# A transformer layer: the per-pair softmax offset of the attention computed during the pair before

## The edit

The squares, norms, maxima, scaling and broadcast for pair j+1 are issued during pair j: all four projections of the next pair in quarter 0 (at steps 0, 4, 8 and 12, in pair 0 at 2, 6, 10 and 14), the q norms at steps 1 and 3 of quarter 1, the k norms at steps 1 and 3 of quarter 2, the broadcast at step 1 of quarter 3. Pair 0's own chain stays ahead of the loop. The norm matmul has a column of ones in place of a two-column selector, so the norms are those of both heads together, and the offset comes from them; the maximum over the two heads, with its transpose and reduction, is gone. The three fences have a cell each in place of one in common. The order on VectorE is: the side work of a quarter, then the copies of `ps_aE` and `ps_aO`.

```diff
@@ -492,22 +476,131 @@
 
                 def emit_qk_tail(v, j):
                     v.wait_ge(s_xe, xu["xe"])
+                    if j >= 1:
+                        v.wait_ge(s_qk, j)
                     v.wait_ge(s_v, n["v"])
-                    v.tensor_copy(fence, k_sb[0:1, j * S: j * S + 1]).then_inc(s_qk, 1)
+                    v.tensor_copy(fence_qk, k_sb[0:1, j * S: j * S + 1]).then_inc(s_qk, 1)
                     if j >= 1:
                         v.wait_ge(s_pe, pe_knrm[j - 1])
                     s2q_val[j] = vop(v, "tensor_mul", q2buf,
                                      q_sb[:, j * S:(j + 1) * S],
                                      q_sb[:, j * S:(j + 1) * S])
 
+                def emit_norm(t, j, th, sval):
+                    t.wait_ge(s_v, sval)
+                    pe_use_slot(t)
+                    ins = None
+                    for nn in range(2):
+                        ins = t.matmul(
+                            ps_x[0:1, nn * 512:(nn + 1) * 512], onescol_bf,
+                            q2buf[:, th * 1024 + nn * 512: th * 1024 + (nn + 1) * 512],
+                            start=True, stop=True)
+                    ins.then_inc(s_pe, 1)
+                    n["pe"] += 1
+                    xu["n"] += 1
+                    return n["pe"]
+
+                def v_reduce(v, pe_val, col):
+                    v.wait_ge(s_pe, pe_val)
+                    v.wait_ge(s_xe, xu["xe"])
+                    v.wait_ge(s_v, n["v"])
+                    v.reduce_max(crow[0:1, col:col + 1], ps_x[0:1, 0:1024],
+                                 axis=AX.X).then_inc(s_xe, 1)
+                    xu["xe"] += 1
+
+                def emit_crep_T(t, j):
+                    t.wait_ge(s_v, cscale_val[j])
+                    pe_use_slot(t)
+                    t.matmul(ps_x[:, 0:1], ones_sb, crow[0:1, 4:5],
+                             start=True, stop=True).then_inc(s_pe, 1)
+                    n["pe"] += 1
+                    xu["n"] += 1
+                    pe_crep[j] = n["pe"]
+
+                def emit_cneg_V(v, j):
+                    v.wait_ge(s_pe, pe_crep[j])
+                    v.wait_ge(s_xe, xu["xe"])
+                    v.wait_ge(s_v, n["v"])
+                    v.tensor_copy(cneg[:, j:j + 1],
+                                  ps_x[:, 0:1]).then_inc(s_xe, 1)
+                    xu["xe"] += 1
+                    v.wait_ge(s_xe, xu["xe"])
+                    if j >= 1:
+                        v.wait_ge(s_cg, j)
+                    v.wait_ge(s_v, n["v"])
+                    v.tensor_copy(fence_cg, cneg[0:1, j:j + 1]).then_inc(s_cg, 1)
+
+                qn_pe = {}
+                kn_pe = {}
+                cscale_val = [None] * (NPAIR + 1)
+
+                def c_qn_V(v, j):
+                    v_reduce(v, qn_pe[(j, 0)], 9)
+                    v_reduce(v, qn_pe[(j, 1)], 10)
+                    v.wait_ge(s_xe, xu["xe"])
+                    vop(v, "tensor_max", crow[0:1, 5:6],
+                        crow[0:1, 9:10], crow[0:1, 10:11])
+                    v.wait_ge(s_pe, qn_pe[(j, 1)])
+                    s2k_val[j] = vop(v, "tensor_mul", q2buf,
+                                     k_sb[:, j * S:(j + 1) * S],
+                                     k_sb[:, j * S:(j + 1) * S])
+
+                def c_kn_V(v, j):
+                    v_reduce(v, kn_pe[(j, 0)], 9)
+                    v_reduce(v, kn_pe[(j, 1)], 10)
+                    v.wait_ge(s_xe, xu["xe"])
+                    vop(v, "tensor_max", crow[0:1, 6:7],
+                        crow[0:1, 9:10], crow[0:1, 10:11])
+                    if j >= 1:
+                        v.wait_ge(s_pe, pe_crep[j - 1])
+                    vop(v, "tensor_add", crow[0:1, 4:5],
+                        crow[0:1, 5:6], crow[0:1, 6:7])
+                    cscale_val[j] = vop(v, "tensor_scalar_mul", crow[0:1, 4:5],
+                                        crow[0:1, 4:5], -0.505)
...
+                @blk.tensor
+                def _(t):
+                    qn_pe[(0, 0)] = emit_norm(t, 0, 0, s2q_val[0])
+                    qn_pe[(0, 1)] = emit_norm(t, 0, 1, s2q_val[0])
+
+                @blk.vector
+                def _(v):
+                    c_qn_V(v, 0)
+
+                @blk.tensor
+                def _(t):
+                    kn_pe[(0, 0)] = emit_norm(t, 0, 0, s2k_val[0])
+                    kn_pe[(0, 1)] = emit_norm(t, 0, 1, s2k_val[0])
+                    pe_knrm[0] = n["pe"]
+
+                @blk.vector
+                def _(v):
+                    c_kn_V(v, 0)
+
+                @blk.tensor
+                def _(t):
+                    emit_crep_T(t, 0)
+
+                @blk.vector
+                def _(v):
+                    emit_cneg_V(v, 0)
+
                 for j in range(NPAIR):
                     I0 = 4 * j
+                    jn = j + 1
+                    have_next = jn < NPAIR
...
+                    for qq in range(4):
+                        I = I0 + qq
+
                         @blk.tensor
-                        def _(t, j=j, hh=hh):
+                        def _(t, j=j, qq=qq, I=I, jn=jn, have_next=have_next):
+                            side = {}
+                            if qq == 0 and have_next:
+                                ppos = (2, 6, 10, 14) if j == 0 else (0, 4, 8, 12)
+                                for gi, (w, hh) in enumerate(
+                                        (("q", 0), ("q", 1), ("k", 0), ("k", 1))):
+                                    side.setdefault(ppos[gi], []).append(
+                                        ("proj", jn, w, hh))
+                                if j == 0:
+                                    for c in range(TC):
+                                        side.setdefault(c, []).insert(0, ("v", c))
+                            elif qq == 1 and have_next:
+                                side[1] = [("qn", jn, 0)]
+                                side[3] = [("qn", jn, 1)]
+                            elif qq == 2 and have_next:
+                                side[1] = [("kn", jn, 0)]
+                                side[3] = [("kn", jn, 1)]
+                            elif qq == 3 and have_next:
+                                side[1] = [("cr", jn)]
...
                             for c in range(TC):
+                                for item in side.get(c, ()):
+                                    kind = item[0]
+                                    if kind == "v":
                                         emit_vchunk(t, item[1])
+                                    elif kind == "proj":
+                                        emit_proj(t, item[1], item[2], item[3])
+                                    elif kind == "qn":
+                                        qn_pe[(item[1], item[2])] = emit_norm(
+                                            t, item[1], item[2], s2q_val[item[1]])
+                                    elif kind == "kn":
+                                        kn_pe[(item[1], item[2])] = emit_norm(
+                                            t, item[1], item[2], s2k_val[item[1]])
+                                        if item[2] == 1:
+                                            pe_knrm[item[1]] = n["pe"]
                                     else:
+                                        emit_crep_T(t, item[1])
                                 emit_scores(t, I, c)
                                 if c >= 2:
                                     emit_att(t, I, c - 2)
                             emit_att(t, I, TC - 2)
                             emit_att(t, I, TC - 1)
 
+                        @blk.vector
+                        def _(v, j=j, qq=qq, I=I, jn=jn, have_next=have_next):
+                            if qq == 0:
+                                if j == 0:
+                                    ppos = {2: ("q", 0), 6: ("q", 1),
+                                            10: ("k", 0), 14: ("k", 1)}
+                                    for c in range(TC):
+                                        v.wait_ge(s_pe, vch_pe[c])
+                                        v.wait_ge(s_v, n["v"])
+                                        v.tensor_add(
+                                            vt3[:, c * 16:(c + 1) * 16, 0:64],
+                                            ps_x[:].rearrange("p (h e) -> p h e", e=64),
+                                            bvrep_sb.rearrange("p (h e) -> p h e", e=64)
+                                        ).then_inc(s_xe, 1)
+                                        xu["xe"] += 1
+                                        v.wait_ge(s_xe, xu["xe"])
+                                        if c >= 1:
+                                            v.wait_ge(s_vt, c)
+                                        v.wait_ge(s_v, n["v"])
+                                        v.tensor_copy(
+                                            fence_vt,
```

(129 more changed lines are left out.)

## What the kernel has to compute

```python
q = jnp.einsum('bsd,hde->bhse', x, wq) + bq      # x: (8, 2048, 1024), 16 heads of 64
k = jnp.einsum('bsd,hde->bhse', x, wk) + bk
v = jnp.einsum('bsd,hde->bhse', x, wv) + bv
scores = jax.nn.softmax(jnp.einsum('bhse,bhte->bhst', q, k) * scale, axis=-1)
att = jnp.einsum('bhst,bhte->bhse', scores, v)
...
x = x + _L0_attn_ref(_layernorm(x, axis=-1), ...)
x = x + _L0_ffn_ref(_layernorm(x, axis=-1), ...)   # five linear layers, 1024 and 4096 wide
return x
```

## The kernel as it stood

| what | us |
|---|---|
| the two timed runs | 4029.77 and 4507.14 |
| the profiled execution, its own time | 4025.57 |
| its span (core 7, the slowest; the cores span 4010.1 to 4024.0) | 4024.0 |
| PE busy | 3420.9 (85%) |
| ACT busy | 805.1 (20%) |
| DVE busy | 480.3 (12%) |

### One profiled run, no edit

The page is one execution under the profiler, slowest core; times in us unless marked ns, Lnnn a source line. Parts: engine busy times, 40 slices in busy tenths (PEclk is TensorE's granted clock), DMA queues, the critical chain, the costliest instruction groups (busy, mean ns, idle before and its releaser), DMA issues.

```text
span 4024.0 us, 35685 instructions; the slowest of 8 cores (4010.1 to 4024.0 us)
## 1 busy us (share of the span) xinstructions
PE 3420.9 (85%) x14716; PEld 1387.2 (34%) x14716; DVE 480.3 (12%) x461; ACT 805.1 (20%) x741; POOL 151.8 (4%) x291
## 2 busy tenths in 40 slices
PE   2377776776868658889999999998889999999999
PEld 0122221211213223334444444443334444444444
DVE  0522122222113230300000000000120000000000
ACT  1015555555660112000000000002100000000000
POOL 0000000000000001100000000001110000000000
PEclk9598778877886879999999999999999999999999
DMA  6000000000101314444444444454444444444445
GB/s 147 0 1 1 1 1 1 1 1 1 22 1 43 130 29 63 63 76 74 78 80 74 73 78 80 73 126 89 63 69 73 77 80 73 74 78 80 74 74 141
DMA packets 49790, 237.47 MB, mean 59 GB/s; under 512 B 7953, under 2 KB 8018, under 8 KB 28514
## 3 DMA queue, kind: packets, MB, share of 16 engines
q0 software_dynamic: 40320, 193.04, 28.1%
q1 hardware_dynamic: 9314, 42.15, 3.0%
HBM read 411.20 MB, written 16.78 MB: 106 GB/s over the span
## 4 chain that ended last, share of the span: by engine, by line
PE 57%; DMA 5%; issue 1%; ACT 1%; DVE 0%; POOLq 0%; ACTq 0%; DVEq 0%
PE ps_f L1031 57%; DMA wb<-w 4%; ACT hbufA L1051 1%; DMA wb<-h 0%; DVE hbufB L1067 0%; DVE ostg L1078 0%; ACT hbufB L1051 0%; POOLq L1001 0%; ACTq L1047 0%; DVEq L1065 0%; DVEq L1064 0%; DVEq L1077 0%; DVEq L1075 0%
## 5 line engine op out<-in xcount | busy, mean ns | idle before, releaser
L1031 PE MATMUL ps_f<-hbufB,wb 128*128 128x512 bf16 x5120 | 1110.2, 380 | 15.4 <-DMA wb<-h 12.5
L1031 PE MATMUL ps_f<-hbufA,wb 128*128 128x512 bf16 x4096 | 884.4, 379 | 2.9 <-ACT hbufA L1051 2.9
L1031 PEld LDWEIGHTS ps_f<-hbufB,wb 128*128 128x128 bf16 x5120 | 501.8, 98 | 623.8 <-issue 23.3
L737 ACT ACTIVATE pbuf<-ps_sc,cneg 128x1024 bf16<-128x1024 f32 x512 | 531.2, 1128 | 262.6 <-PE ps_sc L444 262.3
L1031 PEld LDWEIGHTS ps_f<-hbufA,wb 128*128 128x128 bf16 x4096 | 400.6, 98 | 486.7 <-issue 3.9
L1031 PE MATMUL ps_f<-act_bf,wb 128*128 128x512 bf16 x2048 | 457.2, 380 | 123.9 <-DMA wb<-w 56.1
L1031 PEld LDWEIGHTS ps_f<-act_bf,wb 128*128 128x128 bf16 x2048 | 193.4, 97 | 388.8 <-issue 174.9
L1078 DVE SCALAR_TENSOR_TENSOR ostg<-ps_f,s_sb,x2rb 128x1024 f32<-128x1024 f32 x16 | 20.5, 1284 | 1992.7 <-PE ps_f L1031 1992.7
L444 PE MATMUL ps_sc<-q_sb,k_sb 64*128 64x512 bf16 x1024 | 213.2, 418 | 52.2 <-ACT pbuf L737 38.6
L464 PE MATMUL ps_aE<-pbuf,vt_sb 128*65 128x512 bf16 x512 | 223.2, 436 | 37.2 <-DVE q_sb L707 22.4
L1051 ACT ACTIVATE hbufB<-ps_f,sh_sb 128x1024 bf16<-128x1024 f32 x64 | 71.3, 1114 | 816.0 <-PE ps_f L1031 816.0
(11 more groups left out here) (100 smaller groups left out, 1025.4 us busy)
## 6 DMA issues: line engine op xcount, KB each, us to landing
wb<-h POOLq DMA_DIRECT2D x128, 1024.0 KB, 8.4
wb<-w POOLq DMA_DIRECT2D x128, 256.0 KB, 4.0
wb<-w POOLq DMA_DIRECT2D x16, 1024.0 KB, 9.1
xrb<-xst SPq DMA_DIRECT2D x8, 1024.0 KB, 4.6
x2hbm<-x2buf SPq DMA_DIRECT2D x8, 1024.0 KB, 15.2
x2rb<-x2hbm SPq DMA_DIRECT2D x16, 512.0 KB, 9.5
out_fm<-ostg SPq DMA_DIRECT2D x16, 512.0 KB, 8.9
wqld<-wq POOLq DMA_DIRECT2D x1, 2048.0 KB, 16.7
```

The lines of the kernel that those rows point to most:

```text
L737: sc.activation(pbuf[:, (c % 4) * 1024:(c % 4) * 1024 + 1024], ps_sc[:, (c % 2) * 1024:(c % 2) * 1024 + 1024], AF.Exp, bias=cneg[:, j:j + ...
L1031: ins = t.matmul(ps_f[:, (i % 2) * 1024 + nn * 512:(i % 2) * 1024 + (nn + 1) * 512], wb[i % 2][:, k * 128:(k + 1) * 128], rhs[:, k * rstri ...
```

## On the chip

New time over old: 0.9622, so faster.

The changed kernel takes 0.9622 of the time of the kernel before, with a 95% interval of 0.9591 to 0.9652: 4030.1 us before, so about 3878 us, 152 us less. Some executions of every kernel here, before too, had one die at a lower granted clock and took longer; they are in the median of all 11 executions, 3892.79 us, and not in the ratio. The forecast was 3888 us.

The account below looks back on a forecast made before the run. The prediction took the serial chain at each head pair's end, where ScalarE waits, to lie on the path. 161 - 14 - 21 - 5 + 17 = 138 us off 4025.57 us gave 3888 us, range 3845 to 3950.

Parts of the forecast that it names:

- The chain leaves the path in seven places, 161 us: Attention loop, ends of head pairs: seven of eight serial chains leave the path, 22.95 us each, 161 us saved.
- The copies at a pair's end stay, 14 us: Pair ends in the attention loop: the copies remain, costing some 2 us a pair, 14 us in all.
- The interleaved norms cost 3 us a pair, 21 us: TensorE's queue between scores: norm matmuls, the second two waiting for a reduction, cost 3 us a pair, 21 in all.
- Four projections directly behind value chunks in pair 0, 5 us: Pair 0: four projections directly follow value chunks and wait for their evacuation, costing some 5 us.
- The clock behind the gap gives back 17 us: Scores behind each gap: the lower granted clock there costs about 2.5 us a pair, so 17 us are gained.
- The way to the other side, stalls of TensorE's in-order queue that give all 23 us a pair back: Norms and packed projections stall behind VectorE, starving ScalarE: nearly all 23 us a pair return, 4035 us; within 2%, chance 0.13.
- The later stages untouched: Stages after the attention loop: the change leaves them untouched.

## Afterwards

### Why the prediction was right, and where its sum was off

The main cause is the one forecast. Before, ScalarE, which has 540 us of work in the attention loop, waited 160.8 us at the heads of seven head pairs for a serial chain of norms, reductions and a broadcast. The change runs that chain during the pair before, and the wait fell to 29.1 us. With the chain alone put back between the pairs, everything else as changed, the loop took 942.1 us instead of 816.5, so the chain's position carries 126 of the loop's 158.5 us (975.0 before), net of what the moved chain costs. The forecast was 138 us less in all, and the measured ratio of 0.9622 is 152 us less. That the sum came this near is in part luck: it left out one gain of some 31 us and put another some 15 us too high. The waits below are ScalarE's, summed over its timeline on the profiled core.

- **The chain leaves the path in seven places, 161 us: right.** The wait for the offset's fence is gone from ScalarE. In the kernel with the chain put back it waits 175.1 us at the heads (a projection stands there too); in the changed one 29.1 us.

- **The copies at a pair's end stay, 14 us: somewhat too high.** After the change ScalarE idles 4.65 us at six heads, where the next pair's first projection stands, and 1.20 us at the last one, where none does. So the boundary costs 1.2 us a pair, 8.4 us in all, and the projection 3.45 us at each of six heads. Within a pair a projection holds ScalarE 3.01 us, so moving six of them to the heads cost 2.6 us.

- **The interleaved norms cost 3 us a pair, 21 us: right.** With the chain of pairs 1 to 7 left out the loop took 795.2 us, 21.3 us less. The cost is more than TensorE's time in the norm matmuls: the second norm waits 0.65 us for the reduction of the first, as both use the one PSUM buffer `ps_x`, and where the scores behind it ran at the lower clock ScalarE idled 2.79 us. At the twelve such places of pairs 1 to 6 it waited 32.0 us, and 14.7 without the norms.

- **Four projections directly behind value chunks in pair 0, 5 us: near.** The stretch of pair 0 grew from 165.45 to 172.92 us, 7.5 us, and holds pair 1's norms too. Its waits grew from 85.2 to 92.5 us, and without the interleaved norms to 88.9, so 3.7 us are left for the projections.

- **Not in the sum: the wait of each pair's fourth projection, 31.5 us.** This is the term that was missing. All projections use the one buffer `ps_x`, and before the change VectorE emptied the third one only behind the copies of its quarter; TensorE waited for that with the fourth, and ScalarE for the scores behind it. TensorE's wait (total, times, longest), and one such place:

```profile
PE ps_x L408 <- DVE k_sb L487: 29.6, 7, 4.2
```

```profile
608.12 1.28 DVE L487 TENSOR_SCALAR k_sb<-ps_x,bks 128x1024 bf16<-128x1024 f32 x1
609.55 5.82 PE L408 MATMUL ps_x<-act_bf,wkld 128*128 128x512 bf16 x16 [4.22 <-DVE k_sb L487]
...
615.86 4.12 ACT L737 ACTIVATE pbuf<-ps_sc,cneg 128x1024 bf16<-128x1024 f32 x4 [8.47 <-PE ps_sc L444]
```

ScalarE waited 49.6 us at the fourth projections of pairs 1 to 6. With the projections in one quarter, the evacuations stand ahead of the copies, and it waits 18.1 us there, 3.01 us each:

```profile
426.35 4.13 ACT L724 ACTIVATE pbuf<-ps_sc,cneg 128x1024 bf16<-128x1024 f32 x4 [3.01 <-PE ps_sc L434]
```

It isn't the clock: with the old order and the clock held up by useless matmuls in the gap the wait was still 48.0 us, and with the chain put back between the pairs but the projections left packed it was 18.1.

- **The clock behind the gap gives back 17 us: right as a price, but hardly any of it came back.** This is the term that was mis-sized. The price was measured with the serial chain untouched: matmuls of no use in the gap held the clock at 1.00, and the loop took 940.8 us instead of 975.0, 13.0 us of it inside the gap and 18.8 us in waits for scores outside. The change itself didn't collect this. ScalarE's waits in pairs 1 to 7 apart from heads, quarter starts and projections were 43.5 us before and 28.7 with the clock held up, but 41.5 in the changed kernel without interleaved norms: 2 us less. The granted clock over the loop did rise, from 0.83 to 0.93, but ScalarE's waits fell little by it. This split between projections and clock is read from traces; no run moved the chain and left the projections spread. The Trainium skill, "TensorE: Matmul & The Clock Gate", Part 1, says that "the default state is throttled, and activity releases the throttle"; the traces agree, with 0.60 granted in a gap of 22.60 us in which TensorE was busy 5.81 us, and 1.00 in one filled with matmuls.

- **The way to the other side, stalls of TensorE's in-order queue that give all 23 us a pair back: didn't happen.** What came back is the 3.0 us a pair above. The projections packed into the first quarter didn't hurt but helped: with the short chain between the pairs, packing them (and taking their evacuations out of the gap) brought the loop from 952.5 to 942.1 us.

- **The later stages untouched: right.** They took 2813.1 to 2817.8 us before and 2813.2 to 2823.0 after.

With what the traces show, the sum reads 160.8 - 8.4 - 2.6 - 21.3 - 3.7 + 31.5 + 2 = 158.3 us, and the loop became 158.5 us shorter.

The account of the loop by runs, each step the difference of two measured medians: 975.0, minus 22.5 for the shorter chain, minus 10.4 for the packing, minus 125.6 for moving the chain, is 816.5 us. The split holds for this order of steps. With the chain already moved, packing should be worth more than 10.4 us, since the projection at a head then runs in 3.62 us and not in 5.25: an estimate from the terms above is 31.5 - 2.6 - 3.7 = 25 us, which no run tested.

### What to carry to other kernels

A chain of small operations that two engines hand back and forth costs its whole length when a third, busy engine waits at its end, however little work is in it; here 22.95 us a pair, with TensorE busy 5.81 us. Issued one stage earlier, in pieces with other work between them, it cost 3.0 us a pair, mostly where two of its pieces shared one buffer. When such a gap is priced, the clock behind it is a term of its own, but it is a gain only if the engine at the end was waiting for it: 18.8 us of waits went when the clock was held up, 2 us when the chain was moved. And a change that moves other work along with the chain changes that work's waits too. Here the largest term outside the chain was one buffer that a queue of copies held for 4.2 us too long, seven times, and it stood in the waits of the kernel before.

### What the runs showed that I had not expected

- Shortening the chain by about 1 us a gap (160.8 to 153.4 us in seven) gave 22.5 us in the loop. Equal pairs of one kernel differ, too: before, the pair from 635.72 to 749.28 us took 113.56 us at a granted clock of 0.86, the two ahead of it 119.36 and 119.41 us at 0.80. So the same work got one clock or the other here, and a small shift in time can change which; what decides it stays open.
- In the kernel with the chain put back, the projection at a pair's head stood behind the gap. The granted clock of the next 23.80 us was 1.00, against 0.81 before, where scores came first: the projection ran at the low clock (5.25 us for its 16 matmuls instead of 3.62). It saved nothing in the end: over the last 42 us of that pair the clock was 0.88, and ScalarE's waits apart from heads, quarter starts and projections were 39.5 to 43.5 us, against 43.5 before.
- ScalarE loads its table for 1.28 us at the head of every pair, before and after the change, though it computes nothing but Exp there. It follows the wait, so it lies on the path in all of these kernels.
